# Transposed score masks of an attention stage: from mask matmuls to a minimum on VectorE, in two thirds of their places

## The chip, the cores and the metric

One Trainium2 chip. The kernel runs as one program on 8 cores that don't speak to one another; each core takes half of the positions of one of four sequences. The metric is the device time of the slowest core in microseconds.

## The reference, cut to what matters

Three layers on x (4 x 750 x 64): a convolution, a linear attention with decay, and a block of softmax attention and a mixture of experts. The change lies in the softmax attention:

```python
scores = jnp.einsum('bhtd,bhsd->bhts', q, k) / jnp.sqrt(jnp.float32(HD))
causal = jnp.tril(jnp.ones((Tx, Tx), dtype=bool))
scores = jnp.where(causal[None, None], scores, jnp.float32(-1e+30))
att = jax.nn.softmax(scores, axis=-1)
y = jnp.einsum('bhts,bhsd->bhtd', att, v).transpose(0, 2, 1, 3).reshape(Bx, Tx, Cx)
x = x + y @ wo.T
```

with T = 735 positions, 4 heads of 16 and 2 key heads.

## The kernel before, in words

Everything is written by hand, one instruction stream per engine, with semaphores between them; nothing reorders it. The order in the code is the order on the engine. A core owns every second position of a sequence (3 tiles of 128 query columns, 368 of them used) and needs the keys of all positions, as two sides s of 3 tiles m each.

The softmax attention goes through the scores twice. The first time (raw_scores, L1020 to L1038) TensorE makes the scores with queries on the partitions, adds a mask on the diagonal by a second matmul (eye_b times neg_q, L1037), and VectorE reduces them to the negated row maxima (reduce_raw, L706), eight times. GpSimd splits each maximum into two bfloat16 parts (L371, L373), TensorE turns them to rows (max_row, L1051), and ScalarE (groups 0 and 1, L475) or VectorE (groups 2 and 3, L714) copies these rows under the queries, so that the second product has the maximum taken off already.

The second time (scores, L1055 to L1070) keys are on the partitions. There are eight score groups, listed by SCORE (L253) as (part, key head): n = 0 to 7 are parts 0, 0, 1, 1, 2, 3, 2, 3. Each fills 768 columns of a pair of PSUM banks (SCORE_BANK, L254). Where queries and keys of a block lie on the diagonal, a mask matmul (L1066) adds -1e30 to 256 columns: eye_b times neg_k. Groups 0 and 1 have none, groups 2 to 7 two each, twelve in all. ScalarE then takes the exponential of the 768 columns into probs (L516), and times_v (L1080) multiplies it by the values, which carry a column of ones for the denominator. times_v(0) needs groups 0 and 1, times_v(1) groups 2 and 3, times_v(2) groups 4 and 6, times_v(3) groups 5 and 7. The order on TensorE, by hand (L1114 to L1131 and L1165 to L1170), is: score 0, max_row 1, raw scores 6 and 7, score 1, score 2, max_row 2, score 3, times_v(0), max_row 3, score 4, score 5, times_v(1), score 6, score 7, denominators(0), times_v(2), times_v(3). A group writes its bank pair only when the exponential of the group that held it before is done.

VectorE's order there is: eight reductions, two row copies (L714), the router's scaling (L718), take_y(0) (L724, the product of the first 112 columns), divide(0), take_y(1), take_y(2). GpSimd makes the bfloat16 masks at L361 to L365 and, behind the last maxima, adds two tensors in SBUF into base (L378), which is used much later (L1193).

Of the kernel before, what the change touches and what calls it, by code (L numbers as in the profile page):

```python
# [41 lines left out]
NEG = -1e30  # L42
# [39 lines left out]
def audio_tower(nc, x_first, x_second, conv_c, norm_c, bias_row, q_decay, attn_c, out_c, w13, w2, out):  # L82
    f32, f32r, bf16 = mybir.dt.float32, mybir.dt.float32r, mybir.dt.bfloat16
    ALU, ACT, AX = mybir.AluOpType, mybir.ActivationFunctionType, mybir.AxisListType

    with ExitStack() as ctx:
        def sb(name, shape, dt=f32):
            return ctx.enter_context(nc.sbuf_tensor(name, shape, dt))

        def sem(name):  # L90
            return ctx.enter_context(nc.semaphore(name))
# [5 lines left out]
        part = {}  # L97
# [17 lines left out]
        eye_b = sb("eye_b", [128, 128], bf16)  # L115
        neg_q = sb("neg_q", [128, 256], bf16)
        neg_k = sb("neg_k", [128, 256], bf16)

        h = sb("h", [128, W])
# [29 lines left out]
        probs = sb("probs", [128, 4, NKV, 768])  # L151
# [24 lines left out]
        def bank(n, m=None):  # L176
            return psum[:, n, :] if m is None else psum[:, n:m, :]
# [30 lines left out]
        raw_done, raw_read, max_step, max_parts_ready, max_t_done, max_rows_ready, last_rows_ready = (  # L208
            sem(n) for n in ("raw_done", "raw_read", "max_step", "max_parts_ready", "max_t_done", "max_rows_ready",
                             "last_rows_ready"))  # L210
        score_done, probs_ready, y_done, y_ready, den_done, den_log, rden_ready, yn_ready, wo_done = (
            sem(n) for n in ("score_done", "probs_ready", "y_done", "y_ready", "den_done", "den_log", "rden_ready",
                             "yn_ready", "wo_done"))

        x3_ready, sq3_ready, ms_done, ln3_done, rs3_ready, flat_ready, base_ready = (
# [35 lines left out]
        LATE = [(m, s, 256, 128) for m in range(TILES) for s in range(2)]  # L251
        PARTS = [LATE[:3], LATE[3:]] + [[(0, s, 0, 256), (1, s, 128, 128)] for s in range(2)]
        SCORE = [(0, 0), (0, 1), (1, 0), (1, 1), (2, 0), (3, 0), (2, 1), (3, 1)]  # L253
        SCORE_BANK = (6, 6, 4, 6, 4, 6, 4, 6)  # L254
        RAW_BANK = (0, 2, 4, 6, 0, 2, 4, 0)

# [9 lines left out]
        def row_places(k):  # L266

            tiles, g, _ = GROUPS[k]
            return q_t[STACK:ROWS, 2 * g:2 * g + 2, 128 * tiles[0]:128 * tiles[-1] + 128]

        def rows_in_bank(k):
            w = 128 * len(GROUPS[k][0])
            return bank(ROW_BANK)[STACK:ROWS, 0:2 * w].rearrange("p (h t) -> p h t", h=2)
# [6 lines left out]
        def cols(i):  # L280

            return slice(128 * i, min(128 * i + 128, USED))
# [60 lines left out]
        @block.gpsimd  # L343
        def _(pool):
            nc.gpsimd.memset(v_aug[:], 0.0).then_inc(pool_made, 1)
            pool.wait_ge(pool_made, 1)
            nc.gpsimd.memset(k_t[STACK:].bitcast(f32), 1.0).then_inc(pool_made, 1)
            pool.wait_ge(pool_made, 2)
            pool.wait_ge(p_masked, 2)
            nc.gpsimd.memset(q_t[STACK:].bitcast(f32), 0.0).then_inc(pool_made, 1)  # L350
            pool.wait_ge(pool_made, 3)
            nc.gpsimd.memset(v_aug[:, :, :, :, HD:HD + 1], 1.0).then_inc(pool_made, 1)
            pool.wait_ge(pool_made, 4)
            nc.gpsimd.memset(base[OTHER], 0.0).then_inc(pool_made, 1)
            pool.wait_ge(pool_made, 5)
            nc.gpsimd.memset(x3_sq[:, USED:], 0.0).then_inc(pool_made, 1)
            pool.wait_ge(pool_made, 6)
            nc.gpsimd.memset(weight_parts[:].bitcast(f32), 0.0).then_inc(pool_made, 1)

            pool.wait_ge(attn_in, 16)  # L360
            nc.gpsimd.tensor_copy(spread[:], part["spread"]).then_inc(spread_made, 1)  # L361
            nc.gpsimd.tensor_copy(eye_r[:], part["ident"]).then_inc(masks_made, 1)
            nc.gpsimd.tensor_copy(eye_b[:], part["ident"]).then_inc(masks_made, 1)
            nc.gpsimd.tensor_copy(neg_q[:], part["neg_q"]).then_inc(masks_made, 1)
            nc.gpsimd.tensor_copy(neg_k[:], part["neg_k"]).then_inc(masks_made, 1)  # L365

            for k, (tiles, g, reduced) in enumerate(GROUPS):
                pool.wait_ge(raw_read, reduced)
                whole = neg_max[:, tiles[0]:tiles[-1] + 1, 2 * g:2 * g + 2]
                parts = max_parts[:, tiles[0]:tiles[-1] + 1, 2 * g:2 * g + 2]  # L370
                nc.gpsimd.tensor_copy(parts[:, :, :, 0], whole).then_inc(max_step, 1)  # L371
                pool.wait_ge(max_step, k + 1)
                nc.gpsimd.tensor_tensor(parts[:, :, :, 1], whole, parts[:, :, :, 0], ALU.subtract)\  # L373
                  .then_inc(max_parts_ready, 1)

            pool.wait_ge(cent2_ready, 1)
            pool.wait_ge(x2_ready, 1)
            nc.gpsimd.tensor_tensor(base[OWN], cent2[:], x2[:], ALU.add).then_inc(base_ready, 1)  # L378

        @block.scalar  # L380
        def _(act):
# [128 lines left out]

            for n, (some, g) in enumerate(SCORE):
                if n == 1:
                    max_rows(1)
                act.wait_ge(score_done, n + 1)
                first = SCORE_BANK[n]
                nc.scalar.activation(probs[:, some, g], bank(first, first + 2).rearrange("p a t -> p (a t)")[:, 0:768],  # L516
# [48 lines left out]
        def _(v):  # L565
# [143 lines left out]
            for n in range(len(RAW)):  # L709
                reduce_raw(n)  # L710

            for k in (2, 3):
                v.wait_ge(max_t_done, k + 1)
                nc.vector.tensor_copy(row_places(k), rows_in_bank(k)).then_inc(last_rows_ready, 1)  # L714


            v.wait_ge(out_in, 16)
            nc.vector.tensor_scalar(part["router"][OWN], part["router"][OWN], part["ln_w"][OWN, 1:2], None, ALU.mult)\  # L718
              .then_inc(router_made, 1)

            def take_y(n):
                v.wait_ge(y_done, min(n, 1) + 1)
                at = cols(ORDER[n])
                nc.vector.tensor_copy(y_sb[:, at], bank(Y_BANK[ORDER[n]])[:, at]).then_inc(y_ready, 1)  # L724

            def divide(n):
                v.wait_ge(y_ready, n + 1)
                v.wait_ge(rden_ready, n + 1)
                at = cols(ORDER[n])
                nc.vector.tensor_tensor(y_n[:, at], y_sb[:, at], rden[:, at], ALU.mult).then_inc(yn_ready, 1)  # L730
# [13 lines left out]
            def norm(n):  # L744
# [2 lines left out]
                nc.vector.scalar_tensor_tensor(out=flat[OWN, at], in0=x3_sq[OWN, at], scalar=part["ln_w"][OWN, 1:2],  # L747
                                               in1=rs3[:, at], op0=ALU.mult, op1=ALU.mult).then_inc(flat_ready, 1)

            take_y(0)  # L750
            divide(0)
            take_y(1)
            take_y(2)
# [85 lines left out]
        def _(pe):  # L839
# [215 lines left out]
            def scores(n):  # L1055

                some, g = SCORE[n]
                at = 0
                for m, s, t0, w in PARTS[some]:
                    place = bank(SCORE_BANK[n] + at // 512)[:, at % 512:at % 512 + 2 * w]\  # L1060
                        .rearrange("p (h t) -> p h t", h=2)
                    diag = t0 == 128 * m
                    last = nc.tensor.matmul(place, k_t[:, g, m, s, :], q_t[:, 2 * g:2 * g + 2, t0:t0 + w], start=True,  # L1063
                                            stop=not diag)
                    if diag:
                        last = nc.tensor.matmul(place[:, :, 0:128], eye_b[:],  # L1066
                                                neg_k[:, 128 * s:128 * s + 128].unsqueeze(1).broadcast_to([128, 2, 128]),
                                                start=False, stop=True)
                    at += 2 * w
                last.then_inc(score_done, 1)  # L1070

            def times_v(some, which=slice(None)):

                pe.wait_ge(probs_ready, SCORE.index((some, NKV - 1)) + 1)
                starts = np.cumsum([0] + [2 * w for _, _, _, w in PARTS[some]]).tolist()
                for at, (m, s, t0, w) in list(zip(starts, PARTS[some]))[which]:
                    used = min(w, USED - t0)
                    for hh in range(NH):
                        g, of_two = hh // 2, hh % 2
                        last = nc.tensor.matmul(bank(2 - some // 2)[HG * hh:HG * hh + HG, t0:t0 + used], v_aug[:, s, m, g, :],  # L1080
                                                probs[:, some, g, at + w * of_two:at + w * of_two + used],
                                                start=some % 2 == 0 and at == 0,
                                                stop=some % 2 == 1 and (m, s, t0, w) == PARTS[some][-1])
                return last
# [7 lines left out]
            def score(n):  # L1092
# [3 lines left out]
                if n in (4, 6):  # L1096
                    pe.wait_ge(last_rows_ready, n // 2 - 1)
                held = [k for k in range(n) if SCORE_BANK[k] == SCORE_BANK[n]]
                if held:
                    pe.wait_ge(probs_ready, held[-1] + 1)  # L1100
                else:
                    raws = [k for k in range(len(RAW)) if set(raw_banks(k)) & {SCORE_BANK[n], SCORE_BANK[n] + 1}]
                    pe.wait_ge(raw_read, raws[-1] + 1)
# [329 lines left out]
```

## Time and profile before

| what | us |
| --- | --- |
| median of 3 runs | 73.65 |
| lowest, highest | 73.26, 74.8 |
| profiled execution, own time | 73.39 |
| its span, first to last instruction, slowest core (5) | 71.6 |
| spans of the other cores | 70.9 to 71.5 |

The page of the profile describes the slowest core of one execution. Times of rows are microseconds from the start of the span. PE is the matmuls of TensorE, PEld its weight loads, DVE is VectorE, ACT ScalarE, POOL GpSimd. The ends of matmuls are modelled, so that the start of one to the start of the next tells more than the duration of one. The mean granted clock of TensorE is 0.99 to 1.00 of full speed on all cores.

### The profile page before, as it was taken

To read this page: it belongs to the slowest core of one execution; us is meant where nothing else is said; L and a number is where in the kernel's file an instruction comes from. 1 tells how busy PE (TensorE), PEld (TensorE's weight loads), DVE (VectorE), ACT (ScalarE), POOL (GpSimd) and SP (SyncE) were. 2 spreads that over 40 slices of the span, in tenths; PEclk is the share of its full clock that TensorE was granted. 3 is DMA by queue.
4 is the path that set the end of the run, shared out by engine and by line. 5 is a ranking of instruction groups with operands and counts; after the bars stand their busy time and mean duration, and the time that the engine had idled before them with its cause. 6 is when DMAs were issued, how large, how long until landed. Compare 5 with 4: busy or idle time off the path is not lost.

```text
span 71.6 us, 1456 instructions; the slowest of 8 cores (70.9 to 71.6 us)
## 1 busy us (share of the span) xinstructions
PE 65.1 (91%) x552; PEld 39.4 (55%) x552; DVE 39.0 (54%) x112; ACT 35.9 (50%) x89; POOL 8.5 (12%) x25
## 2 busy tenths in 40 slices
PE   3999699999999999998989999899999999999900
PEld 1334576558777749635557777666646553424300
DVE  4262855128640035999999851054478079896020
ACT  0629813536512296685035847828799992400020
POOL 6400000000008940000222420000000000000000
PEclk9999999999999999999999999999999999999999
DMA  0998602850039930000000000000000000000002
GB/s 0 157 206 226 200 15 40 320 218 0 0 68 313 388 141 0 0 9 0 0 0 0 0 9 0 0 0 0 0 0 9 0 0 0 0 0 0 0 0 53
DMA packets 1752, 4.25 MB, mean 59 GB/s; under 512 B 337, under 2 KB 914, under 8 KB 1746
## 3 DMA queue, kind: packets, MB, share of 16 engines
q1 hardware_dynamic: 1458, 3.90, 18.1%
q10 hardware_dynamic: 288, 0.26, 1.3%
q8 instruction: 4, 0.07, 0.4%
q14 instruction: 2, 0.02, 0.1%
HBM read 4.07 MB, written 0.09 MB: 58 GB/s over the span
## 4 chain that ended last, share of the span: by engine, by line
PE 74%; DVE 10%; ACT 6%; DMA 4%; issue 1%; DVEq 0%
PE psum L857 7%; PE psum L1218 7%; PE psum L1238 6%; PE psum L1247 5%; DVE neg_max L706 5%; PE psum L1063 5%; PE psum L1080 4%; DMA conv_t<-in_conv_c 4%; DVE k_t L695 3%; PE psum L891 2%; PE psum L900 2%; PE psum L998 2%; PE psum L912 2%; ACT L398 2%; PE psum L1066 2%; PE psum L866 2%
## 5 line engine op out<-in xcount | busy, mean ns | idle before, releaser
L516 ACT ACTIVATE probs<-psum 128x768 f32<-128x768 f32 x8 | 6.2, 809 | 3.7 <-PE psum L1063 2.0
L846 PE MATMUL psum<-idle 128*128 128x512 bf16 x17 | 6.7, 543 | 1.2 <-DVE idle L566 1.2
L706 DVE TENSOR_REDUCE neg_max<-psum 128x1 f32<-128x768 f32 (+2 forms) x8 | 7.1, 952 | 0.1
L857 PE MATMUL psum<-x_in,w_conv 128*64 128x192 f32 x64 | 6.4, 344 | 0.6 <-DVE w_conv L603 0.6
L857 PEld LDWEIGHTS psum<-x_in,w_conv 128*64 128x64 f32 x64 | 4.5, 143 | 2.8 <-DVE w_conv L603 0.9
L824 DVE TENSOR_TENSOR hid<-psum,hid 128x368 f32<-128x368 f32 x12 | 5.5, 529 | 0.1
L553 ACT ACTIVATE hid<-psum 128x368 f32<-128x368 f32 x12 | 4.7, 476 | 1.4 <-PE psum L1218 1.4
L1063 PE MATMUL psum<-q_t,k_t 128*128 128x256 f32 (+1 forms) x20 | 5.1, 360 | 0.3 <-DVE neg_max L706 0.3
L1218 PE MATMUL psum<-flat,w_t 64*128 64x112 f32 (+5 forms) x48 | 5.3, 399 | 0.0
L1035 PE MATMUL psum<-k_t,q_t 128*128 128x512 f32 (+1 forms) x16 | 4.8, 401 | 0.4 <-DVE k_t L695 0.4
L1238 PE MATMUL psum<-routed,w_t 64*128 64x368 f32 (+1 forms) x32 | 4.6, 494 | 0.0
L846 PEld LDWEIGHTS psum<-idle 128*128 128x128 bf16 x17 | 2.0, 126 | 4.3 <-issue 2.8
L1247 PE MATMUL psum<-hid,w_t 128*64 128x368 f32 x24 | 3.9, 476 | 0.0
L1063 PEld LDWEIGHTS psum<-q_t,k_t 128*128 128x128 f32 x20 | 3.4, 194 | 0.9 <-issue 0.6
L562 ACT ACTIVATE odd_sum<-psum 64x368 f32<-64x368 f32 x1 | 0.5, 474 | 6.4 <-PE psum L1247 6.4
L350 POOL MEMSET q_t<- 64x1536 f32 x1 | 1.4, 1372 | 19.1 <-DVE p_lin L630 19.1
L1035 PEld LDWEIGHTS psum<-k_t,q_t 128*128 128x128 f32 x16 | 2.8, 195 | 1.3 <-issue 0.6
L1218 PEld LDWEIGHTS psum<-flat,w_t 64*128 64x128 f32 (+1 forms) x48 | 2.4, 158 | 1.9 <-issue 0.9
L818 DVE TENSOR_TENSOR routed<-psum,flat 128x368 f32<-128x368 f32 x4 | 2.1, 539 | 2.5 <-PE psum L1226 2.5
L672 DVE SCALAR_TENSOR_TENSOR xn<-psum,attn_t,rsn 128x192 f32<-128x192 f32 x2 | 0.8, 418 | 4.7 <-ACT rsn L438 4.7
L1037 PE MATMUL psum<-neg_q,eye_b 128*128 128x256 bf16 x12 | 3.3, 283 | 0.0
L1080 PE MATMUL psum<-probs,v_aug 128*32 128x112 f32 (+2 forms) x80 | 3.1, 289 | 0.2 <-ACT probs L516 0.2
(173 smaller groups left out, 119.9 us busy)
## 6 DMA issues: line engine op xcount, KB each, us to landing
attn_t<-in_attn_c SPq DMA_DIRECT2D x1, 993.0 KB, 5.8
w_t<-in_w SPq DMA_DIRECT2D x1, 768.0 KB, 6.9
out_t<-in_out_c SPq DMA_DIRECT2D x1, 424.0 KB, 5.3
w_t<-in_w SPq DMA_DIRECT2D x1, 384.0 KB, 7.4
norm_t<-in_norm_c SPq DMA_DIRECT2D x1, 292.0 KB, 7.0
conv_t<-in_conv_c ACTq DMA_DIRECT2D x2, 128.0 KB, 4.2
conv_t<-in_conv_c SPq DMA_DIRECT2D x1, 256.0 KB, 5.6
x_in<-in_x_first SPq DMA_DIRECT2D x1, 200.0 KB, 4.5
```

The lines of the kernel that those rows point to most:

```text
L516: nc.scalar.activation(probs[:, some, g], bank(first, first + 2).rearrange("p a t -> p (a t)")[:, 0:768], ACT.Exp).then_inc(probs_ready, 1)
L553: nc.scalar.activation(hid[:, m], bank(GATE_BANKS[m // 2][m % 2])[:, 0:USED], ACT.Silu).then_inc(silu_ready, 1)
L706: nc.vector.tensor_reduce(neg_max[:, i, heads[0]:heads[-1] + 1], src.rearrange("p (h t) -> p h t", t=w), AX.X, ALU.max, negate=True).then_ ...
L824: nc.vector.tensor_tensor(hid[:, m], bank(UP_BANKS[m // 2][m % 2])[:, 0:USED], hid[:, m], ALU.mult)\
L846: nc.tensor.matmul(bank(n), idle[:, 0:128], idle[:], start=True, stop=True)
L857: last = nc.tensor.matmul(bank(n)[SIDES[s], 0:HALF], w_conv[:, j, :], x_in[n][:, s, j:j + HALF], start=(j == 0), stop=(j == PAIRS - 1))
L1035: nc.tensor.matmul(place, q_t[:, hh, 128 * i:128 * i + 128], keys, start=True, stop=not diag)
L1063: last = nc.tensor.matmul(place, k_t[:, g, m, s, :], q_t[:, 2 * g:2 * g + 2, t0:t0 + w], start=True, stop=not diag)
L1080: last = nc.tensor.matmul(bank(2 - some // 2)[HG * hh:HG * hh + HG, t0:t0 + used], v_aug[:, s, m, g, :], probs[:, some, g, at + w * of_two ...
L1218: last = nc.tensor.matmul(bank(GATE_BANKS[j][k])[at, tokens], w13_t[side, 128 * m + at.start:128 * m + at.stop], flat[side, tokens], start ...
L1238: last = nc.tensor.matmul(bank(UP_BANKS[j][k])[at, 0:USED], w13_t[side, 128 * m + at.start:128 * m + at.stop], routed[side, expert // 2], ...
L1247: done = nc.tensor.matmul(bank(1)[side, 0:USED], w2_t[:, m, :], hid[:, m], start=(m == 1), stop=j == JOBS - 1)
```

## The change

Of the twelve mask matmuls in the second product, those of groups 2 to 5 go, eight of twelve. GpSimd makes a tensor limit (0 where a key is later than the query, 1e30 elsewhere) once. VectorE takes the minimum of the exponentials and limit, in place in probs: for groups 2 and 3 in one instruction over 512 columns, for groups 4 and 5 in two instructions over 256 columns. times_v waits for these.

```diff
+        limit = sb("limit", [128, 256])
...
+        CUT_LATER = (2, 3, 4, 5)
...
             nc.gpsimd.tensor_copy(neg_k[:], part["neg_k"]).then_inc(masks_made, 1)
+            nc.gpsimd.tensor_scalar(limit[:], part["neg_k"], -NEG, None, ALU.add).then_inc(limit_made, 1)
...
-            for k in (2, 3):
+            def last_rows(k):
                 v.wait_ge(max_t_done, k + 1)
                 nc.vector.tensor_copy(row_places(k), rows_in_bank(k)).then_inc(last_rows_ready, 1)
 
-
+            def cut_probs(n):
+
+                some, g = SCORE[n]
+                v.wait_ge(probs_ready, n + 1)
+                if some == 1:
+                    place = probs[:, some, g, 256:].rearrange("p (s h t) -> p s h t", s=2, h=2)
+                    most = limit[:].rearrange("p (s t) -> p s t", s=2).unsqueeze(2).broadcast_to([128, 2, 2, 128])
+                    nc.vector.tensor_tensor(place, place, most, ALU.min).then_inc(probs_cut, 1)
+                else:
+                    most = limit[:, 128 * (some - 2):128 * (some - 1)].unsqueeze(1).broadcast_to([128, 2, 128])
+                    first = probs[:, some, g, 0:512].rearrange("p (h t) -> p h t", h=2)[:, :, 0:128]
+                    second = probs[:, some, g, 512:].rearrange("p (h t) -> p h t", h=2)
+                    nc.vector.tensor_tensor(first, first, most, ALU.min).then_inc(half_cut, 1)
+                    nc.vector.tensor_tensor(second, second, most, ALU.min).then_inc(probs_cut, 1)
+
+            v.wait_ge(limit_made, 1)
+            last_rows(2)
+            cut_probs(2)
+            last_rows(3)
+            cut_probs(3)
             v.wait_ge(out_in, 16)
...
+            cut_probs(4)
             take_y(0)
+            cut_probs(5)
             divide(0)
...
-                    diag = t0 == 128 * m
+                    diag = t0 == 128 * m and n not in CUT_LATER
...
                 pe.wait_ge(probs_ready, SCORE.index((some, NKV - 1)) + 1)
+                if some:
+                    pe.wait_ge(probs_cut, (0, 2, 3, 4)[some])
+                if some > 1:
+                    pe.wait_ge(half_cut, some - 1)
```

VectorE from the last reductions to the division of the first tile, the program before (max_t_done is TensorE's turn of the maxima, y_done the value matmuls of part 1):

```order
L706 TENSOR_REDUCE neg_max<-psum 128x2 [waits raw_done] x4
L714 CAST q_t<-psum 2x2x256 [waits max_t_done] x2
L718 TENSOR_SCALAR out_t<-out_t,attn_t 64x8 [waits out_in]
L724 COPY y_sb<-psum 128x112 [waits y_done]
```

The same place in the changed program (its lines are 3 and more further down; probs_ready is ScalarE's exponential):

```order
L709 TENSOR_REDUCE neg_max<-psum 128x2 [waits raw_done] x4
L717 CAST q_t<-psum 2x2x256 [waits max_t_done,limit_made]
L726 TENSOR_TENSOR probs<-probs,limit 128x512 [waits probs_ready]
L717 CAST q_t<-psum 2x2x256 [waits max_t_done]
L726 TENSOR_TENSOR probs<-probs,limit 128x512 [waits probs_ready]
L740 TENSOR_SCALAR out_t<-out_t,attn_t 64x8 [waits out_in]
L731 TENSOR_TENSOR probs<-probs,limit 128x2x128 [waits probs_ready]
L732 TENSOR_TENSOR probs<-probs,limit 128x256
L746 COPY y_sb<-psum 128x112 [waits y_done]
L731 TENSOR_TENSOR probs<-probs,limit 128x2x128 [waits probs_ready]
L732 TENSOR_TENSOR probs<-probs,limit 128x256
```

The first cut has come between the two row copies, the second behind them; those of groups 4 and 5 stand around the copy of y.

TensorE from the turn of the last maxima through groups 4 and 5 to the value matmuls of part 1, the program before:

```order
L1051 MATMUL psum<-eye_b,max_parts 2x128 [waits last_rows_ready,max_parts_ready]
L1051 MATMUL psum<-eye_b,max_parts 2x128 x3
L1063 MATMUL psum<-q_t,k_t 128x512 [waits probs_ready,last_rows_ready]
L1066 MATMUL psum<-neg_k,eye_b 128x2x128
L1063 MATMUL psum<-q_t,k_t 128x256
L1066 MATMUL psum<-neg_k,eye_b 128x256
L1063 MATMUL psum<-q_t,k_t 128x512 [waits probs_ready]
L1066 MATMUL psum<-neg_k,eye_b 128x2x128
L1063 MATMUL psum<-q_t,k_t 128x256
L1066 MATMUL psum<-neg_k,eye_b 128x256
L1080 MATMUL psum<-probs,v_aug 32x112 [waits probs_ready]
```

The same place in the changed program (L1075 is the turn, L1087 the scores, L1108 the value matmuls):

```order
L1075 MATMUL psum<-eye_b,max_parts 2x128 [waits last_rows_ready,max_parts_ready]
L1075 MATMUL psum<-eye_b,max_parts 2x128 x3
L1087 MATMUL psum<-q_t,k_t 128x512 [waits probs_ready,last_rows_ready]
L1087 MATMUL psum<-q_t,k_t 128x256
L1087 MATMUL psum<-q_t,k_t 128x512 [waits probs_ready]
L1087 MATMUL psum<-q_t,k_t 128x256
L1108 MATMUL psum<-probs,v_aug 32x112 [waits probs_cut,probs_ready]
```

Four mask matmuls are gone here, and the value matmuls have a second wait.

## Rows read from the trace of the kernel before

**Rows 1.** The page: its head and its busy shares.
```profile
span 71.6 us, 1456 instructions; the slowest of 8 cores (70.9 to 71.6 us)
PE 65.1 (91%) x552; PEld 39.4 (55%) x552; DVE 39.0 (54%) x112; ACT 35.9 (50%) x89; POOL 8.5 (12%) x25
```

**Rows 2.** Chain that ended last, 40 to 48 us: start, us, what.
```profile
40.21 0.48 PE psum L1063 x2
40.69 0.13 PE psum L1066
...
43.39 0.71 PE psum L1080 x24
...
44.94 0.82 ACT probs L516
45.76 0.14 issue
45.90 1.51 PE psum L1080 x32
```

**Rows 3.** Timeline of TensorE: start, us, instructions, in brackets idle before.
```profile
38.69 0.84 PE L1063 MATMUL psum<-q_t,k_t 128*128 128x256 f32 x5
39.37 0.28 PE L1066 MATMUL psum<-neg_k,eye_b 128*128 128x256 bf16 x1
...
40.19 0.50 PE L1063 MATMUL psum<-q_t,k_t 128*128 128x256 f32 x2
...
40.99 0.78 PE L1080 MATMUL psum<-probs,v_aug 128*32 128x112 f32 x24
41.60 0.39 PE L1051 MATMUL psum<-eye_b,max_parts 128*2 128x128 bf16 x4
41.92 0.50 PE L1063 MATMUL psum<-q_t,k_t 128*128 128x512 f32 x1
...
43.32 0.78 PE L1080 MATMUL psum<-probs,v_aug 128*32 128x112 f32 x24
```

**Rows 4.** Timeline of ScalarE, groups 1 to 3.
```profile
39.33 1.51 ACT L516 ACTIVATE probs<-psum 128x768 f32<-128x768 f32 x2 [0.75 <-PE psum L1063]
41.10 0.81 ACT L516 ACTIVATE probs<-psum 128x768 f32<-128x768 f32 x1 [0.26 <-PE psum L1066]
```

**Rows 5.** Timeline of VectorE.
```profile
33.04 7.16 DVE L706 TENSOR_REDUCE neg_max<-psum 128x1 f32<-128x768 f32 x8
40.25 0.69 DVE L714 CAST q_t<-psum 2x512 fp32r<-2x512 f32 x1
42.03 0.69 DVE L714 CAST q_t<-psum 2x512 fp32r<-2x512 f32 x1 [1.09 <-PE psum L1051]
42.75 0.22 DVE L718 TENSOR_SCALAR out_t<-out_t,attn_t 64x8 f32<-64x8 f32 x1
44.17 0.27 DVE L724 COPY y_sb<-psum 128x112 f32<-128x112 f32 x1 [1.20 <-PE psum L1080]
```

**Rows 6.** Timeline of GpSimd.
```profile
25.43 0.41 POOL L365 CAST neg_k<-attn_t 128x256 bf16<-128x256 f32 x1
34.92 0.19 POOL L371 CAST max_parts<-neg_max 128x2 bf16<-128x2 f32 x1 [9.09 <-DVE neg_max L706]
...
40.53 0.21 POOL L373 TENSOR_TENSOR max_parts<-neg_max,max_parts 128x4 bf16<-128x4 f32 x1
40.68 1.00 POOL L378 TENSOR_TENSOR base<-cent,x 64x384 f32<-64x384 f32 x1
```

**Rows 7.** VectorE's groups by form: busy us, mean ns, idle before.
```profile
L685 DVE TENSOR_TENSOR rot_lo<-rot,rot_hi 128x192 fp32r<-128x192 f32 x2 | 0.7, 359 | 0.1
...
L730 DVE TENSOR_TENSOR y_n<-y_sb,rden 128x112 f32<-128x112 f32 x1 | 0.3, 276 | 2.6 <-ACT rden L485 2.6
```

**Rows 8.** Core 4 by windows: TensorE's busy time first, PEclk last but two.
```profile
67.00:68.00 1.00, 0.24 (x2) 0.00 (x0) 0.18 (x1) 0.47 (x1) 0.00 (x0) 1.00 0.00 0
...
69.00:70.00 1.00, 0.00 (x0) 0.00 (x0) 0.00 (x0) 0.00 (x0) 0.00 (x0) 0.89 0.38 90
```

More of the change, by code:

```diff
@@ L210, in audio_tower @@
                              "last_rows_ready"))
-        score_done, probs_ready, y_done, y_ready, den_done, den_log, rden_ready, yn_ready, wo_done = (
-            sem(n) for n in ("score_done", "probs_ready", "y_done", "y_ready", "den_done", "den_log", "rden_ready",
+        score_done, probs_ready, limit_made, probs_cut, half_cut, y_done, y_ready, den_done, den_log, rden_ready, yn_ready, wo_done = (
+            sem(n) for n in ("score_done", "probs_ready", "limit_made", "probs_cut", "half_cut", "y_done", "y_ready", "den_done", "den_log", "rden_ready",
                              "yn_ready", "wo_done"))
```

## The prediction

> **What bounds the kernel now.** I read four things in this order. First the head of the page and its busy shares [rows 1]: a span of 71.6 us in a profiled execution of 73.39 us, so 1.8 us lie around the span; TensorE is busy for 91% of it, VectorE for 54%. That suggests that every matmul taken away is time gained, but a share over the whole span doesn't say it for one stage. So second the chain of work that ended last, in the attention stage [rows 2]: after the row maxima it runs through TensorE alone from 40.21 us (score group 3, then its two masks, the value matmuls L1080 of part 0, the turn of the maxima L1051, score groups 4 and 5, the value matmuls of part 1, groups 6 and 7), then through one exponential (44.94 to 45.76), 0.14 us of signalling, and the last value matmuls. Third the same stretch engine by engine: TensorE [rows 3], ScalarE [rows 4], VectorE [rows 5], GpSimd [rows 6]. The reader is to see that VectorE reduces without a pause from 33.04 to 40.20 us and is then mostly idle: 0.69 us for a copy of max rows at 40.25, idle until 42.03, 0.69 us again, 0.22 us for the router, idle until 44.17. Fourth, for what the new instructions cost, VectorE's groups by form [rows 7].
>
> **What a mask costs.** In the chain a mask matmul takes 0.12 to 0.13 us [rows 2]. The starts say the same: group 3 fills 40.19 to 40.99 us, that is 0.80 us for three score matmuls and two masks, while five score matmuls of the same size started at 38.69 and the next instruction at 39.37, 0.14 us each [rows 3]. Eight masks at 0.125 us make 1.0 us of TensorE time. This is the most that the change can give back; how much arrives is a question of the waits.
>
> **Masks of group 2 (two).** The first of them starts at 39.37 us [rows 3]. Behind them stand the turn of the maxima and then group 3 at 40.19. Group 3 writes the bank pair that group 1 held, and so waits for the exponential of group 1: it started at 39.33 and, at 0.81 us for one [rows 4], ended at 40.14, 0.05 us before 40.19. TensorE would only wait longer. The exponential of group 2 follows that of group 1 on ScalarE without a pause (the two fill 39.33 to 40.84), whatever TensorE does. Gain 0.
>
> **Masks of group 3 (two).** Group 3 still starts at 40.19 and is through 0.25 us earlier, so value part 0 goes from 40.99 to 40.74, the turn of the last maxima from 41.60 to 41.35 (it needs GpSimd's parts, ready at 40.74, and VectorE's row copy, ready at 40.94 [rows 5, 6], both in time), and its end from 41.99 to about 41.74. The exponential of group 3 starts not at 41.10 but at 40.85 and ends at 41.67. Groups 4 and 5 each lose two masks more: group 4 starts at 41.67 instead of 41.92, group 5 is issued by 42.57 instead of 43.32. If nothing else held TensorE, the value matmuls of part 1 would start at 42.57: 0.75 us won.
>
> **What VectorE adds, and where it is waited for.** The value matmuls of part 1 now wait for the second cut (group 3), and the program puts it on VectorE behind the first row copy, the first cut, and the second row copy. The cut of a group of this part works in place on 512 float32 elements per partition with both operands in SBUF. The trace has no such size. Two operations of that kind stand near it: 112 elements took 276 ns and 192 elements 359 ns [rows 7], 1.04 ns for each further element, so 359 + 320 x 1.04 = 0.69 us for 512 and 0.43 us for 256. As ends I keep 0.55 us (if elements cost less at length) and 0.75 us (if the repeated mask operand costs something).
>
> The queue of VectorE, at these prices: first row copy until 40.94 as now [rows 5]; first cut from 40.97, its exponential having ended at 40.84; this is 0.29 us after GpSimd began to add two SBUF tensors (L378), which takes 1.00 us, to 41.68 [rows 6]. No row of before has a VectorE operation with two SBUF operands beside a GpSimd operation that reads SBUF, so I bound it. Lower bound: the two don't touch each other, and the cut ends at 41.66. Upper bound: it waits for the whole add and runs from 41.71 to 42.40. I take the upper bound, since the nearest row is that add itself, which is one undivided instruction of 998 ns with both operands in the same memory as the cut's.
>
> The Trainium skill (page "SBUF — State Buffer", section "SBUF: two separate sides") says that VectorE and GpSimd contend for a shared port pair as an exclusive lock, held for a whole instruction, which also a VectorE operation with two SBUF inputs needs against a GpSimd operation that reads SBUF. By that rule the cut waits until 41.68; no run here has shown it yet. Without it the sum would be that of the lower bound.
>
> From the upper bound: second row copy 42.43 to 43.12 (its input is there since 41.74); second cut 43.15 to 43.84; 0.14 us of signalling, as behind the exponential in the chain [rows 2]; value part 1 at 43.98 in place of 43.32, that is +0.66 us. From the lower bound: second row copy 41.78 to 42.47, second cut 42.50 to 43.19, value part 1 at 43.33, +0.01 us. So in either case the wait on VectorE eats the whole 0.75 us, and at the upper bound it takes 0.66 us more.
>
> **Behind that.** Groups 6 and 7 keep their masks and stand behind value part 1 in TensorE's order, so they shift by the same 0.66 us, and with them the exponential of group 6 that the chain goes through. The cuts of groups 4 and 5 are two instructions of 0.43 us each: after the router (43.87 to 44.09) the first pair ends before 44.95, the copy of y needs value part 1 (44.76) and ends at 45.22, the second pair ends by 46.1. Value parts 2 and 3 start at 46.56 and 47.3, so these cuts have 1.2 us or more to spare and cost nothing; gone is that cover only if cuts cost twice what I say. The denominators of the first tile, behind group 7, find y ready. GpSimd's new operation (mask limits, 256 columns) comes at 25.8, after a cast of the same size that takes 0.41 us; GpSimd is then idle until 34.92 [rows 6]. Cost 0. No DMA moves.
>
> **Sum.** The two masks of group 2 give 0, the six of groups 3 to 5 give -0.75 (43.32 to 42.57), the wait for the second cut costs +1.41 (42.57 to 43.98): +0.66 us on 73.39, 74.05 us. The median of the three runs shown is 73.65, 0.26 above the profiled execution, and would make it 74.3. I take 74.1.
>
> **Rivals.**
> The first cut and the add side by side (lower bound): value part 1 starts at 43.33; 73.4 to 73.7 us, no change at all. For it: VectorE's first row copy takes the same 0.69 us as the second , though GpSimd's small operation at 40.53 lies beside the first alone [rows 5, 6]. Against it: that copy reads PSUM, so this pair is not of the kind in question.
>
> Cuts cheap and the wait short: if a cut took 0.55 us or less and overlapped the tail of the one before it, part 1 starts near 43.0, -0.3 us: 73.1 to 73.3 us. The utmost, with cuts for free, is -0.75 us, 72.6 us, 1.0%. Against: VectorE shows nothing but a linear price [rows 7].
>
> Slower, over the limit: TensorE's pause. It has nothing to do from about 42.6 until 43.98 (some 1.4 us), where before it had no pause. If the granted clock fell behind it to the lower of its two levels, 1.2 in place of 2.4 GHz, the chain's TensorE pieces from 43.39 to 44.92 and from 45.90 to 47.41 us [rows 2], 3.0 us, would take twice as long: +3.0 and +0.66, 77.1 us. Against it: on core 4 TensorE was done at 67.2 us (0.24 us of work in 67 to 68), and the granted clock of that stretch was 1.00 and that of 69 to 70 us still 0.89 [rows 8]; a pause of 1.4 us is shorter than the 1.8 us from 67.2 to 69. It decides only if a second such wait lengthens the pause.
>
> A smaller slower case: add and cut slow each other beyond taking turns, or the masks' limit on GpSimd at 25.8 holds up VectorE's normalization there: +0.9 to +1.3 us, 74.3 to 75.0.
>
> **How the numbers follow.** Turn-taking, 74.1 us (own range 73.8 to 74.6): 0.55. Side by side, 73.5: 0.24. Cheap cuts, 73.2: 0.08. More contention, 74.7: 0.09. Clock, 77.1: 0.04. The limit of 2%, about what a measurement of this kernel can tell from no change, is 1.5 us. No gain can reach it (1.0 us is the ceiling), so faster 0.02 for what I don't see; slower 0.06 from the clock and the tail of more contention; the same 0.92. The range: 73.1 (cheap cuts) to 75.0 (more contention), which leaves out the clock case and the utmost gain.
>
> **What would show it.** In the profile after: eight mask matmuls fewer in groups 2 to 5; TensorE idle ahead of value part 1 with a VectorE cut as releaser, for 0.7 to 1.4 us; group 3's start unchanged against the end of the maxima; the first cut starting at the end of GpSimd's add, or showing 1.4 us instead of 0.69. The cuts of groups 4 and 5 are waited for by nobody. It would be wrong if the value matmuls of part 1 start earlier against the end of the maxima than now, if the first cut runs beside the add at 0.69 us, or if a later wait on a cut appears.

## The result and the profile after

The changed kernel takes 1.0103 times as long as the kernel before (95% interval 1.006 to 1.0146), measured between undisturbed runs; the median of its runs is 74.16 us. That is 0.4 to 1.1 us slower: a small loss, inside the 2% that counted as no change, and no gain from eight matmuls fewer.

The page of the profile after, its head and busy shares:

```profile
span 72.1 us, 1451 instructions; the slowest of 8 cores (71.4 to 72.1 us)
PE 62.8 (87%) x544; PEld 38.2 (53%) x544; DVE 42.2 (59%) x118; ACT 35.9 (50%) x89; POOL 9.3 (13%) x26
```

Against [rows 1] TensorE is busy 2.3 us less and the span is 0.5 us longer. The whole-span figure misleads, though: the first 20 us, where the two programs do the same 135 matmuls, count 18.2 us busy before and 16.8 after, and differ as much between the cores of one kernel (16.8 to 18.4 us after). In the stage that was changed, from 38 to 44 us, TensorE was busy for all 6.00 us on all eight cores before and for 4.57 to 4.59 us after: there the masks' time, and more, has become idle time. The timeline of TensorE shows where (the lines of the changed program are 24 to 28 further down: L1087 are the scores, L1075 the turn of the maxima, L1108 the value matmuls):

```profile
38.71 0.96 PE L1087 MATMUL psum<-q_t,k_t 128*128 128x256 f32 x6
39.59 0.38 PE L1075 MATMUL psum<-eye_b,max_parts 128*2 128x128 bf16 x4
40.21 0.62 PE L1087 MATMUL psum<-q_t,k_t 128*128 128x256 f32 x3 [0.23 <-ACT probs L519]
40.76 0.78 PE L1108 MATMUL psum<-probs,v_aug 128*32 128x112 f32 x24
41.37 0.39 PE L1075 MATMUL psum<-eye_b,max_parts 128*2 128x128 bf16 x4
41.69 0.98 PE L1087 MATMUL psum<-q_t,k_t 128*128 128x512 f32 x4
43.85 0.78 PE L1108 MATMUL psum<-probs,v_aug 128*32 128x112 f32 x24 [1.19 <-ACT probs L519]
```

Read beside [rows 3]: group 2 is through at 39.59, but group 3 still starts at 40.21 (40.19 before), with a wait of its own now ahead of it. From there all goes early, 40.76 for 40.99, 41.37 for 41.60, 41.69 for 41.92. Groups 4 and 5 fill 41.69 to about 42.6. Then TensorE waits, and the value matmuls of part 1 start at 43.85 instead of 43.32. The timeline of VectorE has the reason:

```profile
35.66 4.56 DVE L709 TENSOR_REDUCE neg_max<-psum 128x1 f32<-128x768 f32 x5
40.24 0.69 DVE L717 CAST q_t<-psum 2x512 fp32r<-2x512 f32 x1
40.96 1.30 DVE L726 TENSOR_TENSOR probs<-probs,limit 128x512 f32<-128x512 f32 x1
42.29 0.69 DVE L717 CAST q_t<-psum 2x512 fp32r<-2x512 f32 x1
43.01 0.69 DVE L726 TENSOR_TENSOR probs<-probs,limit 128x512 f32<-128x512 f32 x1
43.62 0.22 DVE L740 TENSOR_SCALAR out_t<-out_t,attn_t 64x8 f32<-64x8 f32 x1
```

and that of GpSimd, of which two rows count, the mask limits and the add:

```profile
25.95 0.86 POOL L368 TENSOR_SCALAR limit<-attn_t 128x256 f32<-128x256 f32 x1
...
40.71 1.00 POOL L381 TENSOR_TENSOR base<-cent,x 64x384 f32<-64x384 f32 x1
```

Rows of L726 are the cuts of groups 2 and 3, rows of L717 the copies of max rows. The two cuts are the same instruction on the same shape. The first takes 1.30 us, the second 0.69. The first ran while GpSimd added base (40.71 to 41.71). Behind it the second row copy starts at 42.29, though its input (the turn of the maxima on TensorE, 41.37 and 0.39 long) was there at 41.76, and the second cut ends at 43.70, 0.15 us ahead of the value matmuls.

One warning on reading: the row of the value matmuls names ScalarE's exponential as what ended the 1.19 us, and so does the chain that ended last:

```profile
41.76 0.56 PE psum L1087 x2
42.32 0.02 issue
42.34 1.52 ACT probs L519 x2
43.86 0.77 PE psum L1108 x24
```

By the code these matmuls wait for the exponential of group 3, done long before, and for the second cut. The exponential of group 5 happens to end at 43.85 too, and the profile puts a wait of several semaphores down to what came last. The experiment e1 below settles it.

Since the cores differ by some tenths of a microsecond before this stage, I use two distances in what follows, both from the end of the eight reductions: to the start of the value matmuls of part 1, and to the projection of the first tile (project(0)), which the rest of the program follows. In the kernel before, the reductions end at 40.20 and the value matmuls start at 43.32 [rows 3, 5], so the first is 3.12 us; the projection stands in its timeline of TensorE at

```profile
47.37 0.41 PE L1142 MATMUL psum<-y_n,out_t 128*64 128x112 f32 x2
```

so the second is 7.17 us. In the changed kernel they are 43.85 - 40.22 = 3.63 and, with the projection at

```profile
47.90 0.41 PE L1170 MATMUL psum<-y_n,out_t 128*64 128x112 f32 x2
```

7.68 us. On all eight cores of either kernel they agree within 0.02 us. The stage has lost 0.51 us, which is 0.7% of 73.4 and lies inside the measured interval.

Nothing outside this stage changed in the two profiled executions: the reductions end between 39.50 and 40.20 us on the cores of the kernel before and between 39.47 and 40.21 on those of the changed one, and from the first projection to the end of the span it is 24.2 to 24.3 us on every core of both.

### The profile page after: what moved, and what is told of

Its sections match the earlier page's. It is cut to its first block, busy times and chain, and to the rows that moved or that the text cites. A ratio compares the mean times of both kernels' runs of the same rounds, so it can differ in the third digit from the quotient of the medians.

```text
span 72.1 us, 1451 instructions; the slowest of 8 cores (71.4 to 72.1 us)
## 1 busy us (share of the span) xinstructions
PE 62.8 (87%) x544; PEld 38.2 (53%) x544; DVE 42.2 (59%) x118; ACT 35.9 (50%) x89; POOL 9.3 (13%) x26
## 4 chain that ended last, share of the span: by engine, by line
PE 72%; DVE 10%; ACT 8%; DMA 4%; issue 1%; DVEq 0%
PE psum L881 7%; PE psum L1246 7%; PE psum L1266 6%; PE psum L1275 5%; DVE neg_max L709 5%; PE psum L1087 4%; PE psum L1108 4%; DMA conv_t<-in_conv_c 4%; ACT probs L519 3%; DVE k_t L698 3%; PE psum L915 2%; PE psum L924 2%; PE psum L1022 2%; PE psum L936 2%; ACT L401 2%; PE psum L890 2%
## 5 line engine op out<-in xcount | busy, mean ns | idle before, releaser
L870 PE MATMUL psum<-idle 128*128 128x512 bf16 x17 | 5.6, 472 | 1.2 <-DVE idle L569 1.2
L1087 PE MATMUL psum<-q_t,k_t 128*128 128x256 f32 (+1 forms) x20 | 4.5, 340 | 0.6 <-DVE neg_max L709 0.3
L1108 PE MATMUL psum<-probs,v_aug 128*32 128x112 f32 (+2 forms) x80 | 3.1, 289 | 1.3 <-ACT probs L519 1.2
L1087 PEld LDWEIGHTS psum<-q_t,k_t 128*128 128x128 f32 x20 | 3.0, 191 | 1.2 <-issue 0.7
```

Source lines behind the costliest of these rows:

```text
L870: nc.tensor.matmul(bank(n), idle[:, 0:128], idle[:], start=True, stop=True)
```

## The experiments

Eleven kernels. "Theory A" is that VectorE and GpSimd take turns: the first cut waits until GpSimd's add is done. "Theory B" is that the first cut is slow by itself. Ratios are to the kernel before. e3 and e11 were executed once and have no ratio; what counts there is the trace.

**e1, the add out of the way.** The three lines of base move ahead of the loop over GROUPS on GpSimd:

```diff
+            pool.wait_ge(cent2_ready, 1)
+            pool.wait_ge(x2_ready, 1)
+            nc.gpsimd.tensor_tensor(base[OWN], cent2[:], x2[:], ALU.add).then_inc(base_ready, 1)
+
             for k, (tiles, g, reduced) in enumerate(GROUPS):
```

> The changed kernel with one move: GpSimd adds base (the two SBUF tensors) before its work on the row maxima, at about 31 us, where GpSimd is idle, and not behind it. Theory A, taking turns: the first cut was stretched from 0.69 to 1.30 us because the add was running when it started; it now takes 0.69 us and ends at about 41.65, the second row copy starts when the turn of the maxima is there (41.78), the second cut ends at 43.2 and the value matmuls of part 1 start at about 43.34 against 43.85 in the changed kernel; the time is 0.5 us less than the changed kernel's and within 0.2 us of the kernel before (ratio 1.000 to 1.003). Rival theory B, the first cut is slow by itself (its first use of the limits, or ScalarE writing the same tensor beside it): it stays at 1.30 us, the value matmuls at 43.85, ratio 1.010.

Measured: ratio 1.0018 (0.998 to 1.0057). VectorE's timeline, and TensorE's row for the value matmuls of part 1:

```profile
40.15 0.69 DVE L718 CAST q_t<-psum 2x512 fp32r<-2x512 f32 x1
40.87 0.69 DVE L727 TENSOR_TENSOR probs<-probs,limit 128x512 f32<-128x512 f32 x1
41.70 0.69 DVE L718 CAST q_t<-psum 2x512 fp32r<-2x512 f32 x1
42.42 0.69 DVE L727 TENSOR_TENSOR probs<-probs,limit 128x512 f32<-128x512 f32 x1
```

```profile
43.26 0.78 PE L1109 MATMUL psum<-probs,v_aug 128*32 128x112 f32 x24 [0.70 <-DVE probs L727]
```

Both cuts take 0.69 us, the distances are 3.14 and 7.18 us, within 0.02 us those of the kernel before. Theory B is out. Now the row names the cut as what the matmuls waited for, 0.15 us behind its end at 43.11, as in the changed kernel. ScalarE's timeline confirms that they don't wait for group 5, whose exponential, the second of the lower row, ends only at 43.75, 0.49 us behind their start:

```profile
39.25 2.33 ACT L520 ACTIVATE probs<-psum 128x768 f32<-128x768 f32 x3 [0.75 <-PE psum L1088]
42.24 1.51 ACT L520 ACTIVATE probs<-psum 128x768 f32<-128x768 f32 x2 [0.66 <-PE psum L1088]
```

And with no contention left the kernel is still no faster than before: of the 0.75 us that the six masks of groups 3 to 5 took in the path, 0.70 us is spent waiting for the second cut. That cut could start early, since the exponential of group 3 ends at 41.58 (39.25 and 2.33), but it stands behind the second row copy, which itself waits until 41.70 for TensorE's turn. By the code TensorE needs this copy only for group 6, behind the value matmuls of part 1. With the second cut ahead of the second row copy, my estimate from these rows is a cut that ends at about 42.3, before TensorE is through with group 5 (about 42.5: 43.26 less the wait of 0.70), so that the value matmuls of part 1 would start most of the 0.75 us earlier. This order was not run.

**e2, the masks back, the cuts kept.**

```diff
-                    diag = t0 == 128 * m and n not in CUT_LATER
+                    diag = t0 == 128 * m
```

> The changed kernel with its cuts, but all twelve mask matmuls back; the cuts then change nothing in the numbers. If the path to the value matmuls of part 1 runs through VectorE (row copy, first cut beside the add, second row copy, second cut), the eight masks are worth nothing where they were taken away: the exponential of group 3 ends at 41.91 and the last turn at 41.99, both before VectorE is free at 42.27, so that the value matmuls of part 1 start at 43.85 as in the changed kernel: ratio to the kernel before 1.007 to 1.012. The rival, that masks saved still pay something, expects it slower than the changed kernel by 0.25 us (two masks) to 0.75 us: ratio 1.014 to 1.020.

Measured: ratio 1.0087 (1.0049 to 1.0124), distances 3.63 and 7.68 us, the same as in the changed kernel. The first cut started later, 0.35 us into the add, and took 1.20 us, and so ended at the same distance. The cut, the add and the value matmuls of part 1 are these:

```profile
41.16 1.20 DVE L726 TENSOR_TENSOR probs<-probs,limit 128x512 f32<-128x512 f32 x1
```

```profile
40.81 1.00 POOL L381 TENSOR_TENSOR base<-cent,x 64x384 f32<-64x384 f32 x1
```

```profile
43.95 0.78 PE L1108 MATMUL psum<-probs,v_aug 128*32 128x112 f32 x24 [0.43 <-DVE probs L726]
```

With the masks back TensorE still waits 0.43 us for the second cut. With VectorE's queue as it is, eight mask matmuls can be had for nothing: taking them away gained nothing at all.

**e3, something else in the add's place.** As e1, and behind the loop over GROUPS

```diff
+            nc.gpsimd.memset(spare[:], 0.0)
```

> The changed kernel with the add moved to about 31 us and, where the add was, a GpSimd memset of 128 x 1152 float32 of about the same length (1.0 us), which writes SBUF and reads nothing. Theory A in its narrow form (what is shared is a read side, so that only a GpSimd operation that reads SBUF holds the cut up): the first cut takes 0.69 us. Its wide form (any GpSimd operation on SBUF holds it): the first cut takes about 1.3 us as beside the add. Theory B: 1.3 us as well, but then e1 has 1.3 us too.

Measured: GpSimd and VectorE (the first cut), in the same run:

```profile
40.87 1.06 POOL L383 MEMSET spare<- 128x1152 f32 x1
```

```profile
41.15 0.69 DVE L729 TENSOR_TENSOR probs<-probs,limit 128x512 f32<-128x512 f32 x1
```

The cut lies wholly inside a GpSimd instruction that only writes, and takes its 0.69 us. Distances 3.13 and 7.19 us. The narrow form of theory A holds: an instruction that only writes doesn't hold the cut up.

**e9, e10, e11, how long the cut is held.** e9 writes the add in two instructions of half the columns, where it was:

```diff
-            nc.gpsimd.tensor_tensor(base[OWN], cent2[:], x2[:], ALU.add).then_inc(base_ready, 1)
+            nc.gpsimd.tensor_tensor(base[OWN, 0:HALF], cent2[:, 0:HALF], x2[:, 0:HALF], ALU.add)
+            nc.gpsimd.tensor_tensor(base[OWN, HALF:], cent2[:, HALF:], x2[:, HALF:], ALU.add).then_inc(base_ready, 1)
```

> The changed kernel, its add left where it is but written as two instructions of 192 columns instead of one of 384. If the port is held for one whole GpSimd instruction and passes to VectorE at its end, the first cut (start 40.96) waits for the first half alone, to about 41.15, and takes about 0.85 to 0.9 us; the second half is then the one that waits, and is stretched by 0.4 us or more; the value matmuls of part 1 start at about 43.4 (43.85 in the changed kernel), ratio 1.000 to 1.004. The rival, that both engines share by turns of a few elements, or that GpSimd keeps the port through both instructions, expects a first cut of 1.3 us or more as in the changed kernel, and ratio 1.006 to 1.014.

e10 is e1 with an add of 768 columns over spare tensors in the add's place, e11 the same with a copy:

```diff
+            pool.wait_ge(base_ready, 2)
+            nc.gpsimd.tensor_tensor(spare[:], source[:], source[:], ALU.add)
```

> Base is added early; in the place of the add stands one of 64 x 768 columns over spare tensors, twice the columns, about 1.85 us. If the first cut waits for the whole of it, the cut takes 0.69 plus about 1.45 = 2.1 to 2.2 us, and the value matmuls of part 1 start at 44.7, 0.85 us behind the changed kernel: ratio 1.018 to 1.025. If the wait is by something of a fixed length, the cut takes 1.3 us again and the ratio is 1.006 to 1.014.

> As the long add, but a GpSimd copy of 64 x 768 columns, which reads one SBUF tensor instead of two, about 0.85 us. If any reading GpSimd instruction holds the cut up, as a memset did not, the first cut ends as far before or behind the copy's end as beside the add: start 40.96, 0.69 plus (length of the copy less 0.25 and less 0.14), about 1.1 to 1.2 us. If only an instruction with two inputs does, the cut takes 0.69 us.

The first cut and GpSimd's instruction in each, VectorE's timeline first, e9:

```profile
41.33 0.88 DVE L727 TENSOR_TENSOR probs<-probs,limit 128x512 f32<-128x512 f32 x1
```

```profile
41.08 0.59 POOL L381 TENSOR_TENSOR base<-cent,x 64x192 f32<-64x192 f32 x1
41.63 1.04 POOL L382 TENSOR_TENSOR base<-cent,x 64x192 f32<-64x192 f32 x1
```

e10:

```profile
40.82 1.76 DVE L732 TENSOR_TENSOR probs<-probs,limit 128x512 f32<-128x512 f32 x1
```

```profile
40.57 1.46 POOL L386 TENSOR_TENSOR spare<-source 64x768 f32<-64x768 f32 x1
```

e11:

```profile
41.05 1.10 DVE L732 TENSOR_TENSOR probs<-probs,limit 128x512 f32<-128x512 f32 x1
```

```profile
40.78 0.82 POOL L386 COPY spare<-source 64x768 f32<-64x768 f32 x1
```

Take the cut's own 0.69 us off its end and compare with the end of GpSimd's instruction. The changed kernel: 42.26 - 0.69 = 41.57 against 41.71. e2: 41.67 against 41.81. e9: 41.52 against 41.67. e10: 41.89 against 42.03. e11: 41.46 against 41.60. In all five the cut got going 0.14 to 0.15 us before the end of the one GpSimd instruction that was running when it began, whether that was 0.59 or 1.46 us long and had one input or two. In e9 the second half started while the cut was running and took 1.04 us in place of 0.59: then it was GpSimd's turn to wait, 0.45 us. The same subtraction gives 42.67 - 0.59 = 42.08, 0.13 us before the cut's end at 42.21. So the wait is for one whole instruction, in both directions, and not a sharing by elements.

The times: e9 1.0025 (0.9998 to 1.0053), distances 3.22 and 7.27 us; e10 1.0168 (1.0121 to 1.0216), 4.09 and 8.15; e11 3.43 and 7.48. e10's expectation was too high by about 0.4 us in the cut, and its ratio lies below the 1.018 expected, because I took the add to be 1.85 us long and it was 1.46. Measured by that length it came out as theory A has it, and the wait passed one for one into the stage: the cut takes 0.46 us more than in the changed kernel, and the first distance is 0.46 us longer.

**e4, only the masks that pay.** Groups 2 and 3 keep their masks, no cut stands between the row copies:

```diff
-        CUT_LATER = (2, 3, 4, 5)
+        CUT_LATER = (4, 5)
...
             last_rows(2)
-            cut_probs(2)
             last_rows(3)
-            cut_probs(3)
```

> The changed kernel with masks of groups 4 and 5 alone replaced by cuts; groups 2 and 3 have their mask matmuls and no cut, and the value matmuls of part 1 wait for no cut. By the account of the path the four masks gone are 0.5 us of TensorE in the path, and the cuts of 4 and 5 lie beside other work: the value matmuls of part 1 start at 42.8 (43.32 before), group 6 at 43.5, and the time is 0.5 us below the kernel before: ratio 0.992 to 0.995. The rival (a cut of group 4 or 5 is waited for behind, or ScalarE's exponentials set the pace so that faster scores buy nothing) expects 0.998 to 1.002.

Measured: ratio 0.995 (0.9912 to 0.9989), a gain of 0.1 to 0.9%, small but clear of no change; distances 2.63 and 6.67 us, 0.5 us less than before on all cores. On core 3, for one, TensorE goes from group 5 straight into the value matmuls, and the cuts of group 4 lie in VectorE's idle time:

```profile
41.94 0.96 PE L1085 MATMUL psum<-q_t,k_t 128*128 128x512 f32 x4
42.84 0.78 PE L1106 MATMUL psum<-probs,v_aug 128*32 128x112 f32 x24
```

```profile
43.44 0.42 DVE L731 TENSOR_TENSOR probs<-probs,limit 128x256 f32<-128x256 f32 x1 [0.44 <-ACT probs L519]
43.78 0.42 DVE L732 TENSOR_TENSOR probs<-probs,limit 128x256 f32<-128x256 f32 x1
```

**e6, group 2 as well.** As e1 with CUT_LATER = (2, 4, 5); the value matmuls of part 1 wait for the first cut only.

> Early add; the masks of groups 2, 4 and 5 replaced by cuts, group 3 keeps its masks. The value matmuls of part 1 wait for the cut of group 2 alone, which ends at about 41.6. If the masks of group 2 lie in a wait for ScalarE and are worth nothing, this is the kernel with cuts of 4 and 5 again: group 3 starts at 40.2, value matmuls of part 1 at 42.8, ratio 0.993 to 0.997. The rival, that every mask gone counts 0.125 us, expects 0.25 us more, that is value matmuls at 42.6 and ratio 0.990 to 0.993.

Measured: ratio 0.9918 (0.9871 to 0.9966), which covers both expectations; the trace decides. The distances are 2.63 and 6.67 us, to 0.02 us those of e4, with two masks fewer. TensorE:

```profile
38.87 0.96 PE L1087 MATMUL psum<-q_t,k_t 128*128 128x256 f32 x6
39.76 0.38 PE L1075 MATMUL psum<-eye_b,max_parts 128*2 128x128 bf16 x4
40.37 0.50 PE L1087 MATMUL psum<-q_t,k_t 128*128 128x256 f32 x2 [0.23 <-ACT probs L520]
```

The masks of group 2 turned into a wait of 0.23 us for ScalarE, as foreseen: worth nothing. Its cut costs nothing either, though it stands between the two row copies as in the changed kernel:

```profile
41.13 0.69 DVE L727 TENSOR_TENSOR probs<-probs,limit 128x512 f32<-128x512 f32 x1
42.21 0.69 DVE L718 CAST q_t<-psum 2x512 fp32r<-2x512 f32 x1 [0.39 <-PE psum L1075]
```

Without the add beside it, it is through 0.39 us before the second row copy can start. So of the two cuts it is that of group 3, behind the second copy and directly ahead of the value matmuls, that costs e1 its gain.

**e5 and e8, the early add elsewhere.** e5 is the kernel before with e1's move, e8 is e4 with it.

> The kernel before with GpSimd's add moved ahead of the row maxima, to about 31 us, and nothing else. If the add mattered only because the first cut ran into it, then without cuts the move changes nothing: value matmuls of part 1 at 43.3, ratio 0.998 to 1.002. The rival, that the gain of 0.8% of the early add over the changed kernel came from elsewhere (less GpSimd work late, an earlier base), expects 0.992 to 0.996.

> The kernel with cuts of groups 4 and 5 alone and the early add as well. The first cut there (group 4) starts at 43.4, 1.6 us after the add's end, so the early add should change nothing: value matmuls of part 1 at 42.8, of part 2 at 45.4, ratio 0.992 to 0.997 as without it. The rival, that the add holds up something else on VectorE in that stage (the row copies), expects 0.2 us more, 0.989 to 0.993.

e5: 0.9979 (0.9927 to 1.0032), distances 3.13 and 7.18 us. e8: 0.9935 (0.9883 to 0.9987), distances 2.62 and 6.67. In both the move changes nothing in the stage; the add mattered only where a cut ran into it.

**e7, something to do while waiting.** As e1, with group 6 ahead of the value matmuls of part 1:

```diff
             score(5)
-            times_v(1).then_inc(y_done, 1)
             score(6)
+            times_v(1).then_inc(y_done, 1)
             score(7)
```

> Early add, all four cuts, and score group 6 ahead of the value matmuls of part 1 on TensorE, so that TensorE has it to do while it waits for the second cut. Group 6 needs the exponential of group 4 (43.05 in the early-add run) and starts at about 43.1; the value matmuls of part 1 follow at 43.75, group 7 at 44.45, the last exponential starts at 45.35 and ends at 46.15, and the value matmuls of part 3 end at about 47.1 against 47.3 in the early-add run and 47.4 before: ratio 0.996 to 0.999. The rival, that the wait comes back elsewhere (the values of part 3 wait for ScalarE just as long as TensorE waited before), expects 1.000 to 1.003.

Measured: 1.0003 (0.9953 to 1.0054), projection at 7.20 us: the rival was right. Group 6 waits for ScalarE's exponential of group 4, and the last exponential starts at 45.77, where I had 45.35. The reductions end 0.19 us later on this core than on the one of e1 that I worked from; the other 0.23 us I had wrong:

```profile
43.38 0.46 PE L1088 MATMUL psum<-q_t,k_t 128*128 128x512 f32 x1 [0.64 <-ACT probs L520]
```

```profile
45.77 0.81 ACT L520 ACTIVATE probs<-psum 128x768 f32<-128x768 f32 x1 [0.70 <-PE psum L1091]
```

TensorE's wait of 0.70 us (e1) became one of 0.64 us one place earlier. Counted from the end of the reductions the last exponential starts 5.46 us in, in e7 (45.77 less 40.31) as in e1 (45.58, its end at 46.39 less 0.81, less 40.12), and the last value matmuls still wait for it.

## Why the prediction was right

**The size.** Forecast: 0.66 us over the profiled execution's 73.39, 74.05 us, given as 74.1. Measured: a median of 74.16 us, +1.03% (0.6 to 1.5), inside the range, and a change inside the 2%, to which I had given 0.92. That 74.1 and 74.16 lie so close is luck in part, since one is built on a profiled execution and the other is a median of four. Like for like, the profiled execution went from 73.39 to 73.92 us, +0.53, and the stage lost 0.51 us: the forecast was 0.15 us too high there.

**What a mask costs, and the two of group 2.** 0.125 us each in the path: e4 took four away and gained 0.50 us. The second reading that I gave for it, from the starts, does not bear it out: 0.80 us less three score matmuls at 0.14 leaves 0.19 us a mask. The score matmuls of group 3 take longer, 0.18 us each, than those I compared them with; without its masks the group takes 0.55 us in the changed kernel (40.21 to 40.76), and 0.80 less 0.55 is 0.125 each. The two of group 2 gained 0 (group 3 at 40.21 against 40.19; e6).

**The 0.75 us of groups 3 to 5, eaten by VectorE.** Group 4 came 0.23 us early, where I had 0.25, and the value matmuls late. e1 shows what I called the lower bound: 3.14 us against 3.12, where I had +0.01 us. e2 shows that with this queue the masks are free.

**The price of a cut.** 0.69 us for 512 columns, as worked out from the two rows of [rows 7]; the halves of groups 4 and 5 took 0.41 to 0.42 for the 0.43 assumed.

**The first cut and the add.** Here lay the choice between the bounds. No row of before decided it, and the reason I gave, that the add is one undivided instruction, doesn't say that the cut has to wait for it; the 0.55 against 0.24 was a judgement. e1 and e3 show that the wait was real. The upper bound was the nearer: the cut's row is 1.30 us long, where the bound has 1.43 (40.97 to 42.40). I let the cut begin 0.03 us behind the add's end, and it began 0.14 us before. Counted from the end of the reductions the cut ends after 2.05 us where I had 2.20, and the value matmuls start after 3.63 where I had 3.78; the rest of the queue took what I gave it, so this one term is the 0.15 us by which the forecast was too high. The Trainium skill (page "SBUF — State Buffer", section "SBUF: two separate sides") describes a port pair shared by the two engines as an exclusive lock, held for the whole instruction; a VectorE operation with two SBUF inputs contends for it too, but only against a GpSimd operation that reads SBUF. The runs here agree in what they test: 1.30 us beside an add, 1.10 beside a copy, 0.69 beside a memset, and in e9 a GpSimd add that waits for the cut.

**What I said would cost nothing.** The limits on GpSimd took 0.86 us, twice what I took from the cast, and were still hidden in its idle time. The cuts of groups 4 and 5 were waited for by nobody (e4). TensorE's pause of 1.2 us did not touch the granted clock: its mean was 1.000 on the slowest core. VectorE's normalization at 26.05 us, inside the 0.86 us of the limits, took 0.42 us as before. So the rivals "cheap cuts" and "clock" did not come, nor did "more contention".

**What stays open.** The whole-kernel ratio, 1.0103, is larger than the 0.7% that the stage shows. The traces have nothing outside the stage that differs, and the interval begins at 0.6%, so the difference is within what the executions scatter; the runs don't settle it further. Whether the second cut, put ahead of the second row copy, would win the 0.75 us stays open too.

## What to carry to other kernels

Work that is moved from a full engine to an idle one is paid by its place in the idle engine's queue. Of the cuts here, that of group 3, behind a copy and directly ahead of the matmuls that wait for it, undid the 0.75 us (e1), and one that ran into GpSimd's add cost 0.5 us more; the cuts of groups 4 and 5 were free, so the part of the change whose consumers are far away is the one worth keeping (e4, 0.995). An elementwise operation on VectorE with both inputs in SBUF, if something waits for it, shouldn't start beside a GpSimd instruction that reads SBUF, as the add and the copy here did: move that one, or write it in pieces, for VectorE waited to the end of the piece that was running (e9). And take an instruction off the busiest engine only after asking what its successor waits for.

## What the runs showed of the hardware that I had not expected

The wait for the other engine ends 0.14 to 0.15 us before the recorded end of the GpSimd instruction, for lengths of 0.59 to 1.46 us, and in the one case the other way round 0.13 us before the end of the VectorE instruction (e9). A GpSimd add of 64 x 768 with the same tensor for both inputs took 1.46 us where one of 64 x 384 with two different tensors took 1.00 and one of 64 x 192 took 0.59: less than these two would make it by a straight line, 1.82. A GpSimd tensor_scalar with an add over 128 x 256 float32 took 0.86 us, twice the 0.40 to 0.41 us of the cast of that size to bfloat16.
